# One-hot columns that are also added up, from block 1 on, in a table-lookup and interaction kernel

## The chip, the cores and the metric

The kernel runs on one core of a Trainium2 chip. The metric is the device time of one execution in microseconds (us); three runs before the change gave 458.08, 462.0 and 456.76, median 458.08.

## What is computed

```python
e = stack([tbl_f[ids[:, f]] for f in range(32)], axis=1)   # 2048 x 32 x 128, float32
z = einsum('bnd,bmd->bnm', e, e)[:, iu, ju]                # the 496 pairs n < m
h = concatenate([z, dense_ctx], axis=1)                    # 2048 x 512
h = maximum(h @ W_top1 + b_top1, 0)                        # 512 x 512
h = maximum(h @ W_top2 + b_top2, 0)                        # 512 x 256
y = h @ W_top3                                             # 2048 x 1
```

Twelve of the 32 tables have 1000 or 1250 rows. The other twenty have 1250 to 125000 rows.

## The kernel before, in words

The batch is cut into 8 blocks of 256 rows (two halves of 128). Every block needs 32 embedding rows for each batch row, and gets them in two ways.

**Gathered tables (20).** GpSimd issues one indirect DMA per table and half (L269), 320 in all, which brings 128 rows. Four of them make a group; `gathered` has 5 slots of a group, and GpSimd may fill a slot again once TensorE has turned the group that lay in it (semaphore `turned`, L266). So GpSimd can be at most 20 gathers ahead. TensorE turns a group with four transposes (L539), ScalarE copies it to `embT` (L403).

**Looked-up tables (12).** Their rows stay on chip, split in `high` and `low`, in chunks of 125 rows. VectorE compares a row of ids with the number of the chunk (L327, `is_equal`), which gives a one-hot column for each batch row: two tables at a time, 125x512, or 125x256 for the last two chunks of lookup 4, where only one of its two tables is left. TensorE multiplies the one-hot columns with the chunk (L526, four matmuls for a chunk of two tables), and ScalarE moves the sum to `embT` (L411). A block has 52 such chunks, in six lookups (0 to 5) of 8, 8, 8, 8, 10 and 10. They come in units of up to 4 chunks: VectorE signals `onehot_ready` after the last of a unit, and TensorE waits for that ahead of the unit's matmuls. `onehot` is a ring of 13 places.

**The rest.** TensorE takes the dot products of all pairs (L555), VectorE and ScalarE each move half of them out (L335, L419), they go through memory and come back as `pairs`, and TensorE runs the three layers (L565, L572, L580) for the block before.

**The order** is written out by hand for each engine, and each engine works in that order. For VectorE in block k it is (the lines from L368 on): the second unit of lookup 3 and all of lookups 4 and 5 of block k (24 chunks, called stretch A below); after the row DMA of the next block (SP queue, L230 to L232, which waits for the last one-hot of stretch A) the shift of the ids (L310) and 12 chunks of block k+1; the copy of the dots of half 0; 8 chunks; the copy of a result (L340), which waits for layer 3; 8 chunks, the last 4 of which are the first unit of lookup 3; the copy of the dots of half 1. After that stretch A of block k+1 begins. TensorE in turn goes, after the dots of half 1, through lookups 3, 4 and 5 with one turned group ahead of each, and then begins layer 1.

Of the kernel before, what the change touches and what calls it, by code (L numbers as in the profile page):

```python
# [9 lines left out]
ALU = mybir.AluOpType  # L10
ACT = mybir.ActivationFunctionType

P = 128
# [14 lines left out]
RP = 125  # L28
# [12 lines left out]

UNIT = 4
RING = 13
UNITS = [[range(c, min(c + UNIT, max(CHUNKS[2 * i:2 * i + 2]))) for c in range(0, max(CHUNKS[2 * i:2 * i + 2]), UNIT)]
         for i in range(LOOKUPS)]
UNIT_AT = [sum(len(u) for u in UNITS[:i]) for i in range(LOOKUPS + 1)]
ALL_UNITS = UNIT_AT[LOOKUPS]
UNIT_SIZES = [len(u) for units in UNITS for u in units]
PLACE_AT = [sum(UNIT_SIZES[:n]) for n in range(ALL_UNITS + 1)]
assert PLACE_AT[ALL_UNITS] % RING == 0  # L50

# [28 lines left out]
def unit_no(k, i, u):  # L80

    return ALL_UNITS * k + UNIT_AT[i] + u


def units_before(place):

    k, p = divmod(place - RING, PLACE_AT[ALL_UNITS])
    return ALL_UNITS * k + sum(at <= p for at in PLACE_AT[:-1])
# [14 lines left out]
def build(nc, ids, lookup_ids, lookup_counts, row_counts, first_rows, tables, dense, eye, w1, b1, w2, b2, w3, out):  # L103
    with ExitStack() as ctx:
        def sb(name, shape, dt=F32):
            return ctx.enter_context(nc.sbuf_tensor(name, shape, dt))
# [12 lines left out]
        row_sb = sb("row_sb", [P, NL, BS], F16)  # L119
        first_rows_sb = sb("first_rows_sb", [P, len(ALIKE)])  # L120
        onehot = sb("onehot", [P, RING, 2, BS], F32R)
        high = sb("high", [P, CHUNK_AT[NL] * P], F32R)
# [11 lines left out]
        w3_sb = sb("w3_sb", [P, C2])  # L134
        b1_sb = sb("b1_sb", [P, C1])
        b2_sb = sb("b2_sb", [P, C2])
        h2T = sb("h2T", [P, C2, BS])
        y_sb = sb("y_sb", [P, TILES])

# [136 lines left out]
        def _(dve):  # L276
# [42 lines left out]
            def make_onehots(k, i, units=slice(None)):  # L319

                for u, chunks in list(enumerate(UNITS[i]))[units]:
                    at = PLACE_AT[ALL_UNITS] * k + PLACE_AT[UNIT_AT[i] + u]
                    if at + len(chunks) > RING:
                        dve.wait_ge(onehot_used, units_before(at + len(chunks) - 1))
                    for slot, c in enumerate(chunks):
                        j0, j1 = (2 * i, 2 * i + 2) if c < CHUNKS[2 * i] else (2 * i + 1, 2 * i + 2)
                        inst = nc.vector.tensor_scalar(onehot[0:RP, (at + slot) % RING, j0 - 2 * i:2, :],  # L327
                                                       row_sb[0:RP, j0:j1, :], float(c), None, ALU.is_equal)
                    inst.then_inc(onehot_ready, 1)

            def move_dots(k, h):
# [15 lines left out]
            split_low(1)  # L347
            dve.wait_ge(rows_shifted, 1)
            make_onehots(0, 0)
            split_low(2)  # L350
            split_low(3)
            dve.wait_ge(row_loaded, DMA)
            shift([(n, max(j0, HEAD), j1) for n, (j0, j1) in enumerate(ALIKE)]).then_inc(rows_shifted, 1)
            make_onehots(0, 1)
            dve.wait_ge(rows_shifted, 2)
            for i in range(2, LOOKUPS):
                split_low(2 * i)
                split_low(2 * i + 1)
                make_onehots(0, i)
# [29 lines left out]
        def _(act):  # L389
# [16 lines left out]
            def move_looked(k, i, h):  # L406
                if h == 0:
                    act.wait_ge(onehot_used, unit_no(k, i, len(UNITS[i]) - 1) + 1)
                if k > 0:
# [103 lines left out]
        def _(pe):  # L513
            def look_up(k, i, units=slice(None), first=False):

                for u, chunks in list(enumerate(UNITS[i]))[units]:
                    if u == 0 and (not first or i >= BANKS):
                        pe.wait_ge(looked_free, LOOKUPS * k + (i - BANKS + 1))
                    pe.wait_ge(onehot_ready, ALL_UNITS * k + (UNIT_AT[i] + u + 1))
                    for slot, c in enumerate(chunks):  # L520
                        place = (PLACE_AT[UNIT_AT[i] + u] + slot) % RING
                        for j in (2 * i, 2 * i + 1):
# [219 lines left out]
```

## Time and profile before

| | |
|---|---|
| Median of three runs | 458.08 us |
| The profiled execution: its time / its span | 457.94 us / 456.1 us |
| Busy: TensorE / GpSimd / VectorE / ScalarE | 394.8 / 325.5 / 187.9 / 124.9 us |
| Mean granted TensorE clock | 0.984 |
| One-hot instructions | 416, of them 364 in blocks 1 to 7 |
| Gathers | 320, the last one begins at 426.58 us |

The page gives the busy time of each engine, the chain of work that ended last, and the costliest groups of instructions with the mean time of one. The timeline gives start and duration of each instruction, so that the distance from one start to the next (the pitch) can be read. Where one instruction begins before the one ahead has ended, the pitch and not the duration is what the engine needs for it.

### The profile page before, as it was taken

The page shows a single profiled execution, that of the slowest core. Times are in us where ns is not written, and L with a number is a line of the kernel's source. Part 1 is how long each engine was busy: PE and PEld are TensorE (multiplying, and loading weights), DVE is VectorE, ACT ScalarE, POOL GpSimd, SP SyncE. Part 2 cuts the span into 40 slices and gives each one's busy share as a digit, 9 for nine tenths or more (in the row PEclk, how much of TensorE's full clock was granted, in tenths as well). Part 3 has the DMA queues.
Part 4 walks back from the last instruction along what each step waited for, and adds up shares of the span by engine and source line. Part 5 has one row for each costly group of instructions (what it writes and reads, how often), then busy time and mean ns, then how long its engine had stood idle before and what let it go on. Part 6 is the DMA issues. An engine that isn't in the chain of part 4 may idle for free.

```text
span 456.1 us, 14884 instructions
## 1 busy us (share of the span) xinstructions
PE 394.8 (87%) x6544; PEld 360.5 (79%) x6544; DVE 187.9 (41%) x479; ACT 124.9 (27%) x259; POOL 325.5 (71%) x324
## 2 busy tenths in 40 slices
PE   0387799999799989999799979999899988999566
PEld 0387688988799879888699869998799877987455
DVE  3699473743064432753064431553145432520000
ACT  2244322222122331323222321232222322223212
POOL 4788777777777777777777777777777777777300
PEclk9999999999899999999999998999999999999799
DMA  7888631733136131633136131452327231342330
GB/s 197 217 220 222 243 108 50 145 119 98 53 101 167 46 98 52 143 116 98 52 94 170 47 98 52 111 148 57 93 60 173 80 98 52 103 89 65 90 73 6
DMA packets 53415, 49.05 MB, mean 108 GB/s; under 512 B 42796, under 2 KB 43116, under 8 KB 53256
## 3 DMA queue, kind: packets, MB, share of 16 engines
q1 hardware_dynamic: 25720, 24.48, 19.7%
q0 software_dynamic: 10240, 20.99, 17.5%
q10 hardware_dynamic: 17424, 3.17, 3.9%
q8 instruction: 19, 0.31, 0.3%
q14 instruction: 12, 0.10, 0.1%
HBM read 40.15 MB, written 8.58 MB: 107 GB/s over the span
## 4 chain that ended last, share of the span: by engine, by line
POOL 55%; issue 18%; PE 12%; DMA 7%; DVE 4%; ACT 1%; ACTq 1%; POOLq 0%; SPq 0%
POOL gathered L269 55%; PE looked L526 5%; DMA place<-tbl 4%; PE dots L555 3%; DVE low L305 2%; DVE onehot L327 1%; PE trans L539 1%; PE hidden L565 1%; DMA first_rows_sb<-first_rows 1%; DMA gathered<-tbl,rows_all 1%; ACT high L395 1%; DMA counts_sb<-row_counts 1%; ACTq L206 1%; DMA pairs<-spread 1%; PE hidden L572 0%
## 5 line engine op out<-in xcount | busy, mean ns | idle before, releaser
L269 POOL DMA_INDIRECT gathered<-tbl,rows_all x320 | 325.3, 1016 | 101.8 <-issue 96.0
L526 PE MATMUL looked<-onehot,high 125*128 125x256 f32 x816 | 208.1, 294 | 24.4 <-DVE onehot L327 24.1
L526 PE MATMUL looked<-onehot,low 125*128 125x256 f32 x816 | 201.6, 286 | 0.0
L526 PEld LDWEIGHTS looked<-onehot,high 125*128 125x128 f32 x816 | 158.7, 194 | 27.2 <-DMA eye_sb<-eye 18.7
L526 PEld LDWEIGHTS looked<-onehot,low 125*128 125x128 f32 x816 | 159.0, 195 | 0.0
L327 DVE TENSOR_SCALAR onehot<-row_sb 125x512 fp32r<-125x512 f16 (+1 forms) x416 | 149.4, 429 | 15.6 <-PE looked L526 15.4
L539 PE MATMUL trans<-eye_sb,gathered 128*128 128x128 f32 x320 | 51.4, 284 | 26.0 <-DMA gathered<-tbl,rows_all 20.1
L403 ACT COPY embT<-trans 128x512 f32<-128x512 f32 x80 | 47.1, 589 | 88.8 <-PE trans L539 62.0
L411 ACT COPY embT<-looked 128x256 f32<-128x256 f32 x96 | 33.3, 398 | 129.3 <-PE looked L526 124.3
L539 PEld LDWEIGHTS trans<-eye_sb,gathered 128*128 128x128 f32 x320 | 36.2, 144 | 34.6 <-issue 25.1
L565 PE MATMUL hidden<-pairs,place 128*128 128x256 f32 (+1 forms) x288 | 61.6, 360 | 1.7 <-DMA pairs<-spread 1.5
L555 PEld LDWEIGHTS dots<-embT 128*32 128x32 f32 x4096 | 45.8, 112 | 18.5 <-issue 11.5
L555 PE MATMUL dots<-embT 128*32 128x32 f32 x4096 | 54.4, 202 | 3.9 <-issue 2.8
L565 PEld LDWEIGHTS hidden<-pairs,place 128*128 128x128 f32 x288 | 47.7, 190 | 6.7 <-DMA pairs<-spread 1.7
L335 DVE COPY dots_sb<-dots 128x512 f32<-128x512 f32 x16 | 11.1, 692 | 97.0 <-PE dots L555 97.0
L340 DVE COPY y_sb<-hidden 128x2 f32<-128x2 f32 (+1 forms) x9 | 1.4, 159 | 105.1 <-PE hidden L580 105.1
L572 PE MATMUL hidden<-place 128*128 128x256 f32 (+1 forms) x144 | 30.7, 358 | 0.9 <-ACT place L425 0.9
L425 ACT ACTIVATE place<-hidden,b_sb 128x256 f32<-128x256 f32 (+1 forms) x36 | 16.1, 450 | 48.8 <-PE hidden L565 48.8
L572 PEld LDWEIGHTS hidden<-place 128*128 128x128 f32 x144 | 23.9, 190 | 3.5 <-ACT place L425 1.3
L310 DVE TENSOR_SCALAR row_sb<-row_sb,first_rows_sb 128x768 f16<-128x768 f16 (+3 forms) x17 | 9.9, 623 | 37.6 <-DMA row_sb<-lookup_rows 37.6
L395 ACT CAST high<-place 125x1024 fp32r<-125x1024 f32 (+1 forms) x12 | 13.1, 1102 | 22.7 <-DMA place<-tbl 18.8
L305 DVE TENSOR_TENSOR low<-place,high 125x1024 fp32r<-125x1024 f32 (+1 forms) x12 | 15.3, 1284 | 6.9 <-DMA first_rows_sb<-first_rows 4.0
(15 smaller groups left out, 39.1 us busy)
## 6 DMA issues: line engine op xcount, KB each, us to landing
spread<-dots_sb SPq DMA_DIRECT2D x62, 128.0 KB
row_sb<-lookup_rows SPq DMA_DIRECT2D x7, 768.0 KB
gathered<-tbl,rows_all POOLq DMA_INDIRECT x320
place<-tbl SPq DMA_DIRECT2D x9, 448.0 KB
pairs<-spread SPq DMA_DIRECT2D x56, 32.0 KB
pairs<-spread ACTq DMA_DIRECT2D x56, 32.0 KB
place<-tbl SPq DMA_DIRECT2D x3, 560.0 KB
place<-w SPq DMA_DIRECT2D x1, 1024.0 KB
```

The lines of the kernel that those rows point to most:

```text
L269: nc.gpsimd.indirect_dma_start(out=gathered[:, n % SLOTS, j, :], out_offset=None, in_=tables[f], in_offset=bass.IndirectOffsetOnAxis(ap=ro ...
L305: nc.vector.tensor_tensor(low[0:RP, part], raw[:, j % RAW, 0:CHUNKS[j] * P], high[0:RP, part].bitcast(F32), ALU.subtract).then_inc(low_don ...
L327: inst = nc.vector.tensor_scalar(onehot[0:RP, (at + slot) % RING, j0 - 2 * i:2, :], row_sb[0:RP, j0:j1, :], float(c), None, ALU.is_equal)
L395: nc.scalar.copy(high[0:RP, CHUNK_AT[j] * P:CHUNK_AT[j + 1] * P], raw[:, j % RAW, 0:CHUNKS[j] * P]).then_inc(high_done, 1)
L403: nc.scalar.copy(embT[:, HALVES[h], GROUP * g:GROUP * (g + 1)], trans[:].rearrange("p f b -> p b f")).then_inc(trans_free, 1)
L411: inst = nc.scalar.copy(embT[:, HALVES[h], NG + 2 * i:NG + 2 * i + 2], looked[i % BANKS][:, :, HALVES[h]].rearrange("p f b -> p b f"))
L425: nc.scalar.activation(dst[:, c, cols], hidden[u % 2][:, cols], ACT.Relu, bias=bias[:, c:c + 1]).then_inc(relu_done, 1)
L526: inst = nc.tensor.matmul(looked[i % BANKS][:, j - 2 * i, :], part[0:RP, cols], onehot[0:RP, place, j - 2 * i, :], start=(c == 0 and j == ...
L539: inst = nc.tensor.transpose(trans[:, j, :], gathered[:, n % SLOTS, j, :], eye_sb[:])
L555: inst = nc.tensor.matmul(dots[32 * s:32 * s + 32, t, :], e, e, start=True, stop=True)
L565: inst = nc.tensor.matmul(hidden[c % 2][:, cols], w1_sb[:, r, c * P:(c + 1) * P], pairs[:, r, cols], start=(r == 0), stop=(r == PLANES - 1))
L572: inst = nc.tensor.matmul(hidden[c % 2][:, cols], w2_sb[:, r, c * P:(c + 1) * P], h1T[:, r, cols], start=(r == 0), stop=(r == C1 - 1))
```

## The change

In blocks 1 to 7 the comparison that makes the one-hot columns gets a second operation and a second output: it also adds up its 512 (or 256) ones and zeros in each partition into one column of a new tile, `marks`. There are 26 such columns, used in turn. Nothing reads them. Block 0 keeps the form without the sum. The number of instructions in the program's listing, their order, the waits and the ring stay as they were.

```diff
+MARKS = 2 * RING
...
+        marks = sb("marks", [P, MARKS])
...
-                        inst = nc.vector.tensor_scalar(onehot[0:RP, (at + slot) % RING, j0 - 2 * i:2, :],
-                                                       row_sb[0:RP, j0:j1, :], float(c), None, ALU.is_equal)
+                        ones = onehot[0:RP, (at + slot) % RING, j0 - 2 * i:2, :]
+                        rows = row_sb[0:RP, j0:j1, :]
+                        if k == 0:
+                            inst = nc.vector.tensor_scalar(ones, rows, float(c), None, ALU.is_equal)
+                        else:
+                            mark = (at + slot) % MARKS
+                            inst = nc.vector.tensor_scalar(ones, rows, float(c), None, ALU.is_equal, ALU.add,
+                                                           accum_out=marks[0:RP, mark:mark + 1])
```

## Rows read from the trace of the kernel before

**Rows 1.** The page: shares of the chain that ended last, by engine.

```profile
POOL 55%; issue 18%; PE 12%; DMA 7%; DVE 4%; ACT 1%; ACTq 1%; POOLq 0%; SPq 0%
```

**Rows 2.** The waits: who waited for whom, us in total, times, longest.

```profile
POOL gathered L269 <- issue: 96.0, 315, 0.3
...
PE trans L539 <- DMA gathered<-tbl,rows_all: 20.1, 11, 3.2
...
POOL gathered L269 <- PE trans L539: 1.2, 4, 0.3
```

**Rows 3.** Stretch 60.9 to 427.6, GpSimd's gathers: length, busy us (count), clock, DMA.

```profile
60.90:427.60 366.70, 280.92 (x282) 0.99 0.37 96
```

**Rows 4.** GpSimd's timeline: start, duration, instruction, idle before it.

```profile
212.42 0.95 POOL L269 DMA_INDIRECT gathered<-tbl,rows_all  x1 [0.30 <-issue]
...
255.94 1.09 POOL L269 DMA_INDIRECT gathered<-tbl,rows_all  x1 [0.31 <-issue]
257.33 0.94 POOL L269 DMA_INDIRECT gathered<-tbl,rows_all  x1 [0.30 <-issue]
258.58 0.95 POOL L269 DMA_INDIRECT gathered<-tbl,rows_all  x1 [0.30 <-issue]
```

**Rows 5.** VectorE's timeline, one block.

```profile
199.38 1.18 DVE L310 TENSOR_SCALAR row_sb<-row_sb,first_rows_sb 128x2304 f16<-128x2304 f16 x2 [5.00 <-DMA row_sb<-lookup_rows]
200.59 4.28 DVE L327 TENSOR_SCALAR onehot<-row_sb 125x512 fp32r<-125x512 f16 x12
212.18 0.69 DVE L335 COPY dots_sb<-dots 128x512 f32<-128x512 f32 x1 [7.30 <-PE dots L555]
212.78 1.49 DVE L327 TENSOR_SCALAR onehot<-row_sb 125x512 fp32r<-125x512 f16 x4
...
228.88 0.16 DVE L340 COPY y_sb<-hidden 128x2 f32<-128x2 f32 x1 [12.76 <-PE hidden L580]
...
252.32 4.22 DVE L327 TENSOR_SCALAR onehot<-row_sb 125x512 fp32r<-125x512 f16 x12
```

**Rows 6.** The page: costliest groups, count, busy us, mean ns, idle before them.

```profile
L327 DVE TENSOR_SCALAR onehot<-row_sb 125x512 fp32r<-125x512 f16 (+1 forms) x416 | 149.4, 429 | 15.6 <-PE looked L526 15.4
```

**Rows 7.** VectorE's timeline: the head, and the first one-hots of block 1.

```profile
26.74 2.34 DVE L305 TENSOR_TENSOR low<-place,high 125x1024 fp32r<-125x1024 f32 x2
29.00 2.87 DVE L327 TENSOR_SCALAR onehot<-row_sb 125x512 fp32r<-125x512 f16 x8
...
60.10 1.44 DVE L327 TENSOR_SCALAR onehot<-row_sb 125x512 fp32r<-125x512 f16 x4
```

**Rows 8.** VectorE's timeline: dots copies after half 1, blocks 0, 3, 6.

```profile
78.97 0.69 DVE L335 COPY dots_sb<-dots 128x512 f32<-128x512 f32 x1 [6.57 <-PE dots L555]
...
235.24 0.69 DVE L335 COPY dots_sb<-dots 128x512 f32<-128x512 f32 x1 [3.41 <-PE dots L555]
...
391.76 0.69 DVE L335 COPY dots_sb<-dots 128x512 f32<-128x512 f32 x1 [3.42 <-PE dots L555]
```

**Rows 9.** TensorE's timeline: the first layer-1 matmul after lookup 5, blocks 1, 7.

```profile
94.32 0.60 PE L565 MATMUL hidden<-pairs,place 128*128 128x256 f32 x2
...
407.15 0.60 PE L565 MATMUL hidden<-pairs,place 128*128 128x256 f32 x2
```

**Rows 10.** TensorE's timeline: the end of block 0.

```profile
61.68 0.36 PE L526 MATMUL looked<-onehot,high 125*128 125x256 f32 x1
...
63.66 0.60 PE L539 MATMUL trans<-eye_sb,gathered 128*128 128x128 f32 x4
...
70.80 0.60 PE L555 MATMUL dots<-embT 128*32 128x32 f32 x46
```

**Rows 11.** TensorE's timeline: lookup 2's second unit, and the last block's gather waits.

```profile
231.88 0.39 PE L526 MATMUL looked<-onehot,high 125*128 125x256 f32 x1
...
426.90 0.66 PE L539 MATMUL trans<-eye_sb,gathered 128*128 128x128 f32 x4 [3.25 <-DMA gathered<-tbl,rows_all]
...
429.09 1.11 PE L539 MATMUL trans<-eye_sb,gathered 128*128 128x128 f32 x4 [0.75 <-DMA gathered<-tbl,rows_all]
```

## The prediction

> **What bounds the kernel now.** I read the chain of work first: more than half of it is GpSimd [rows 1]. Its waits say why: GpSimd waits for TensorE 1.2 us in all, and everything else ahead of a gather is the 0.30 us between two of them, while TensorE waits 20.1 us for gathers [rows 2]. So the gathers run back to back from block 0 to the end, and their rate sets the pace. The timeline shows two rates: a gather takes 0.94 to 0.95 us where VectorE makes no one-hots, and 1.09 us where it does (255.94 lies under the twelve one-hots that start at 252.32, 257.33 after them) [rows 4, 5]. From 60.9 us on 282 gathers take 280.92 us [rows 3]; at 0.945 each they would take 266.5. So one-hots, and a few shifts, cost GpSimd about 14 us.
>
> TensorE is close behind. From the dots copy that ends block 0 to the one that ends block 6, 312.8 us pass [rows 8], six blocks. Of the 20.1 us of gather waits 4.0 lie in the last block [rows 2, 11], so about 16.0 lie here: without them TensorE needs (312.8 - 16.0)/6 = 49.5 us for a block. GpSimd undisturbed needs 40 x 1.25 = 49.9 us [rows 4]. VectorE is the loosest engine, 149.4 us of one-hots in all [rows 6], but it works in bursts between waits, and in stretch A TensorE follows it closely.
>
> **The change, part by part.** Nothing moves; 364 one-hots get another price d, the pitch from one to the next. Now it is 0.357 us (4.28/12) [rows 5]. No row shows a summing form. Bounds: if it keeps its rate and the sum costs one more small step, 0.36 + 0.07 = 0.43. If it falls to one element a cycle, the nearest rows are the copy of 512 elements, next start after 0.60 us (212.18 to 212.78) [rows 5], and the subtraction of 1024, pitch (29.00 - 26.74)/2 = 1.13 [rows 7]. These differ by 0.53 us for 512 elements, so 0.07 us of the pitch is fixed. I take a second small step of 0.07 for writing out the sum: d = 0.67. If that step has to wait until the first is through, 0.69 us for the copy [rows 5], d is 0.76, and with the 0.16 us of a two-element copy [rows 5] 0.85. Of these I take 0.67, since consecutive instructions overlap in all rows read here. That the double rate is lost is my choice between two ends: the rows at double rate only map one stored operand.
>
> The Trainium skill (SBUF — State Buffer, "Who interferes with whom") says that a VectorE instruction in a mode with two ports and GpSimd lock each other out of a shared port pair, and that the summing form of this instruction takes no such mode. That would give d at the slow rate and free gathers together. Its "fully blocks" is more than is seen here, 0.15 us of a 0.34 us instruction [rows 4]. The skill (Vector Engine (DVE) Microarchitecture Reference, "Measured stream behaviour on trn2") gives about 75 ns fixed for each instruction; two of them make d an estimated 0.683, and the sum below 2.2 us more.
>
> *The gathers' gain.* One-hots at one element a cycle should leave gathers alone: the gather at 212.42, which begins under the 512-element copy, takes 0.95 [rows 4, 5]. That returns at most the 14 us [rows 3].
>
> *Stretch A, seven times.* It starts when TensorE has finished a block's dots (t = 0). VectorE first copies them, 0.60. Then come 24 chunks. TensorE's last wait in it is for the second unit of lookup 5: after 20 full chunks and 2 half ones (d less 256 elements, 0.27, so 0.40). Ready at 0.60 + 13.4 + 0.80 = 14.8; 0.2 until TensorE has it (the one-hots of 60.10 end at 61.54 and a pitch is 0.08 shorter than a duration; the matmul starts at 61.68 [rows 7, 10]) makes 15.0. Behind it stand this unit's 16 matmuls and 8 more at 0.12 each (16 in 61.68 to 63.66 [rows 10]), 2.9: lookups end at 17.9. Now they end at 94.32 - 78.97 = 15.35 and 407.15 - 391.76 = 15.39 [rows 8, 9], and in a block between at 15.05; I take 15.2. Delay 2.7 a block, times 7 = **+18.9**.
>
> *The end of block 0.* From 60.10 on VectorE makes 4 chunks, a copy and 12 more that TensorE waits for: 60.10 + 16 x 0.67 + 0.60 + 0.2 = 71.6, and 16 matmuls to 73.6, where 70.80 stands now [rows 7, 10]: **+2.8**.
>
> *The rest of a block at nothing.* The row DMA (5.00) and shift (1.18) [rows 5] now begin at 0.6 + 22 x 0.67 + 0.8 = 16.1, and the first unit after them is ready at 16.1 + 6.2 + 2.7 + 0.2 = 25.2; All twelve chunks are done by 30.6. The dots copy behind them begins at 212.18 now, 28.9 after the block's start (one block of 52.0 before 235.24 [rows 8]), and so at 31.6; TensorE comes to the first unit one unit and a part of dots earlier, some 3 us, at 28.6. Neither is late. After the result copy at 228.88 four chunks must be there by 231.88 [rows 5, 11], 3.0 later: 0.08 + 2.68 + 0.2 = 2.96, no slack left. The chunks after those end before the dots at 235.24 [rows 8]. The cover is thin: with d at 0.76 this place costs 0.3 in each block.
>
> *What goes.* TensorE's block without gather waits becomes 49.5 + 2.7 = 52.2, above GpSimd's 49.9. So gathers are no longer late, and all waits for them go: **-20.1**.
>
> Sum: 18.9 + 2.8 - 20.1 = +1.6. TensorE takes over as the bound at almost the old pace. The profiled execution took 457.94 us, 0.14 below the median of the three, so I forecast 457.94 + 1.6, rounded **459.6 us**.
>
> **The rivals.** One hundredth of a us in d is worth about (7 x 22 + 16) x 0.01 = 1.7 us, so d decides.
>
> 1. *The sum costs no step of its own*: d = 0.60, the copy's pitch [rows 5]. Lookups end at 0.6 + 12.0 + 0.66 + 0.2 + 2.9 = 16.35, delay 1.15, x 7 = 8.1; block 0 +1.7. Less 20.1: -10.3, **447.6 us**. TensorE's block is then 50.7, still above 49.9, so the gain stays under the 14 us. For it: sums of 1 number are little work. Against: a second output.
>
> 2. *The two steps don't overlap* (the other side): VectorE in stretch A becomes the bound. It decides from d = 0.70 on. At d = 0.76 lookups end at 0.6 + 15.2 + 0.98 + 3.1 = 19.9, delay 4.7, x 7 = 32.9; block 0 +4.2; the result place 0.3 x 6 = 2; less 20.1: +19, **477 us**. At 0.85 delay 6.6, 46.5 + 5.7 + 4 - 20.1 = +36, 494 us. Against it stand the overlaps in rows 5. The skill (VectorE: DVE Perf Modes, "Two Vector instructions with no wait between them") calls the summing form two instructions, and lets the second start unheld where the operands start in the same group of partitions, as here; a held one would give this rival.
>
> 3. *The gathers stay slowed* because any VectorE write does it: 50 x 0.67 + 0.8 = 34.3 us of one-hots a block touch some 25 gathers, 3.7 us; 49.9 + 3.7 = 53.6 against (427.6 - 60.9)/282 x 40 = 52.0 now [rows 3]: +1.6 x 7 = 11, with block 0's 2.8 **472 us**. Against it is the gather at 212.42.
>
> 4. *The rate stays double*, the change does less than its form suggests: d = 0.43. Stretch A is then not late (12.8 against 15.2); gathers are slowed over 0.43/0.357 as long, 14 x 0.2 = +2.9: **460.8 us**.
>
> **How the numbers follow.** Forecast 0.40, rival 1 0.26, rival 2 0.17, rival 3 0.11, rival 4 0.06. The measurement tells 1%, 4.6 us, from no change. The forecast's own range is d from 0.64 to 0.70, 454.5 to 465; of its 0.40 I put 0.04 below 453.5 and 0.05 above 462.7. Faster: 0.26 + 0.04 = 0.30. Same: 0.31 + 0.06 = 0.37. Slower: 0.17 + 0.11 + 0.05 = 0.33. The range for 8 in 10 reaches from rival 1 to the nearer end of rival 2: **446.5 to 477**. It leaves out the slow end of rival 2 and a little below rival 1.
>
> **What the profile would show.** One-hots of blocks 1 to 7 at about 0.69 us, pitch 0.67 with what writes the sum; VectorE busy near 149.4 + 364 x 0.33 = 270. Gathers at 0.94 to 0.95 throughout after 60 us. TensorE's waits for gathers near nothing, in their place waits for one-hots of 2 to 3 us in each stretch A, GpSimd waiting for TensorE at full slots. Lookups that end 17.9 after the dots. If d is below 0.64 or above 0.70, or if gathers still take 1.09, the forecast falls and the rival with that d or that gather holds.

## The result, and the profile after

The changed kernel takes 453.22 us (median of 6 runs, 451.11 to 453.65) against 458.13 for the kernel before: ratio 0.9866, 95% interval 0.9828 to 0.9903. It is faster by 1.0 to 1.7%, where a forecast of 459.6 us had it slower by 0.3%: inside the range of the forecast, but on the other side of the kernel before. A ratio here leaves runs out that were disturbed, a median of few runs does not, so the two can differ by a few tenths of a per cent.

The page of the changed kernel: its busy times, its chain, and the groups that answer to [rows 1] and [rows 6].

```profile
span 449.9 us, 15248 instructions
...
PE 402.4 (89%) x6544; PEld 368.0 (82%) x6544; DVE 276.7 (62%) x843; ACT 124.9 (28%) x259; POOL 311.4 (69%) x324
...
PE 61%; DVE 22%; DMA 8%; ACTq 3%; SPq 2%; ACT 2%; issue 1%
...
L335 DVE TENSOR_SCALAR_CACHE_REDUCE onehot<-row_sb 125x512 fp32r<-125x512 f16 (+1 forms) x364 | 219.0, 670 | 0.2
...
L335 DVE DVE_READ_ACCUMULATOR onehot<-row_sb 125x1 f32 x364 | 30.0, 83 | 0.0
```

GpSimd has left the chain: TensorE and VectorE hold 83% of it. Each of the 364 one-hots is now two rows, the summing form with a mean of 670 ns where the plain one had 429 [rows 6], and a read of the accumulator with 83 ns. VectorE is 89 us busier, GpSimd 14 us less busy.

GpSimd's gathers from 60.3 us on (length, busy us and count, clock, DMA), to be held against [rows 3], and two of them under summing one-hots, against [rows 4]:

```profile
60.30:413.50 353.20, 267.31 (x282) 1.00 0.39 99
```

```profile
184.30 0.95 POOL L271 DMA_INDIRECT gathered<-tbl,rows_all  x1 [0.30 <-issue]
185.55 0.94 POOL L271 DMA_INDIRECT gathered<-tbl,rows_all  x1 [0.30 <-issue]
```

The same 282 gathers take 267.3 us instead of 280.9: the 14 us that the plain one-hots cost them are back in full.

VectorE's timeline at the start of a stretch A:

```profile
180.32 0.69 DVE L343 COPY dots_sb<-dots 128x512 f32<-128x512 f32 x1 [1.23 <-PE dots L563]
180.93 0.67 DVE L335 TENSOR_SCALAR_CACHE_REDUCE onehot<-row_sb 125x512 fp32r<-125x512 f16 x1
181.53 0.08 DVE L335 DVE_READ_ACCUMULATOR onehot<-row_sb 125x1 f32 x1
181.53 0.68 DVE L335 TENSOR_SCALAR_CACHE_REDUCE onehot<-row_sb 125x512 fp32r<-125x512 f16 x1
```

The read and the next one-hot have the same start, 181.53: the pitch is 0.607 us (the twelve one-hots that start from 180.93 to 187.60 lie 0.606 apart), and the read adds nothing to it.

Who waited for whom, against [rows 2]:

```profile
PE looked L534 <- DVE onehot L332: 21.1, 4, 18.4
...
PEld looked L534 <- DVE onehot L335: 11.3, 25, 0.7
PE looked L534 <- DVE onehot L335: 7.6, 21, 1.6
...
POOL gathered L271 <- issue: 96.9, 318, 0.3
...
POOL gathered L271 <- PE trans L547: 0.3, 1, 0.3
```

The wait of TensorE for gathers, 20.1 us before, has no row any more. In its place stand 21 short ones for summing one-hots, 7.6 us. (The 21.1 us belong to block 0.) GpSimd, though off the chain, does not wait either: TensorE holds it up once, for 0.3 us, and its gathers still follow each other back to back. 353.20 us for 282 gathers make 50.1 us a block, as much as TensorE now takes (50.14, below). The two paces are level.

Where the span's 6.2 us come from can be read off the copies after the dots: of block 0 and block 6 (half 1), and both of block 7. (The times of these two executions, 457.94 and 453.4 us, differ by 4.5; the other 1.7 lie outside the span.) Before, the first two stand at 78.97 and 391.76 [rows 8], the others at

```profile
419.90 0.69 DVE L335 COPY dots_sb<-dots 128x512 f32<-128x512 f32 x1 [17.09 <-PE dots L555]
...
435.86 0.69 DVE L335 COPY dots_sb<-dots 128x512 f32<-128x512 f32 x1 [7.32 <-PE dots L555]
```

and after:

```profile
80.13 0.69 DVE L343 COPY dots_sb<-dots 128x512 f32<-128x512 f32 x1 [2.83 <-PE dots L563]
...
380.94 0.69 DVE L343 COPY dots_sb<-dots 128x512 f32<-128x512 f32 x1 [1.23 <-PE dots L563]
...
410.10 0.69 DVE L343 COPY dots_sb<-dots 128x512 f32<-128x512 f32 x1 [14.45 <-PE dots L563]
...
424.99 0.69 DVE L343 COPY dots_sb<-dots 128x512 f32<-128x512 f32 x1 [9.28 <-PE dots L563]
```

| stretch | before | after | difference | forecast |
|---|---|---|---|---|
| to the end of block 0 | 79.0 | 80.1 | +1.2 | +2.8 |
| blocks 1 to 6 | 312.8 | 300.8 | -12.0 | 6 x 2.7 - 16.0 = +0.2 |
| block 7 | 44.1 | 44.05 | 0 | 2.7 - 4.0 = -1.3 |
| from there to the end | 20.2 | 24.9 | +4.7 | 0 |

So the six blocks gained twelve, and the end gave back almost five. The changed kernel run a second time (below) shows the same: 301.1 us for the six blocks, 43.4 for block 7, 25.7 for the end.

### The profile page after: what moved, and what is told of

Its sections match the earlier page's. It is cut to its first block, busy times and chain, and to the rows that moved or that the text cites. A ratio compares the mean times of both kernels' runs of the same rounds, so it can differ in the third digit from the quotient of the medians.

```text
span 449.9 us, 15248 instructions
## 1 busy us (share of the span) xinstructions
PE 402.4 (89%) x6544; PEld 368.0 (82%) x6544; DVE 276.7 (62%) x843; ACT 124.9 (28%) x259; POOL 311.4 (69%) x324
## 4 chain that ended last, share of the span: by engine, by line
PE 61%; DVE 22%; DMA 8%; ACTq 3%; SPq 2%; ACT 2%; issue 1%
PE looked L534 25%; DVE onehot L335 16%; PE hidden L573 14%; PE dots L563 10%; PE trans L547 6%; PE hidden L580 5%; DMA place<-tbl 4%; ACTq L208 3%; DVE onehot L332 2%; SPq L208 2%; DVE low L307 2%; PE hidden L588 2%; DMA row_sb<-lookup_rows 2%; DVE dots_sb L343 1%; DMA first_rows_sb<-first_rows 1%
## 5 line engine op out<-in xcount | busy, mean ns | idle before, releaser
L271 POOL DMA_INDIRECT gathered<-tbl,rows_all x320 | 311.2, 973 | 101.7 <-issue 96.9
L534 PE MATMUL looked<-onehot,high 125*128 125x256 f32 x816 | 210.8, 296 | 28.8 <-DVE onehot L332 21.1
L335 DVE TENSOR_SCALAR_CACHE_REDUCE onehot<-row_sb 125x512 fp32r<-125x512 f16 (+1 forms) x364 | 219.0, 670 | 0.2
L573 PE MATMUL hidden<-pairs,place 128*128 128x256 f32 (+1 forms) x288 | 66.2, 383 | 1.4 <-DMA pairs<-spread 1.1
L563 PEld LDWEIGHTS dots<-embT 128*32 128x32 f32 x4096 | 47.0, 111 | 20.9 <-issue 14.2
L563 PE MATMUL dots<-embT 128*32 128x32 f32 x4096 | 55.3, 201 | 6.8 <-issue 5.7
L573 PEld LDWEIGHTS hidden<-pairs,place 128*128 128x128 f32 x288 | 52.5, 214 | 6.3 <-DMA pairs<-spread 1.6
L547 PE MATMUL trans<-eye_sb,gathered 128*128 128x128 f32 x320 | 49.6, 277 | 4.7 <-ACT embT L411 3.0
L312 DVE TENSOR_SCALAR row_sb<-row_sb,first_rows_sb 128x768 f16<-128x768 f16 (+3 forms) x17 | 10.7, 664 | 37.9 <-DMA row_sb<-lookup_rows 37.9
L335 DVE DVE_READ_ACCUMULATOR onehot<-row_sb 125x1 f32 x364 | 30.0, 83 | 0.0
```

The lines of the kernel that those rows point to most:

```text
L271: nc.gpsimd.indirect_dma_start(out=gathered[:, n % SLOTS, j, :], out_offset=None, in_=tables[f], in_offset=bass.IndirectOffsetOnAxis(ap=ro ...
L335: inst = nc.vector.tensor_scalar(ones, rows, float(c), None, ALU.is_equal, ALU.add, accum_out=marks[0:RP, mark:mark + 1])
L534: inst = nc.tensor.matmul(looked[i % BANKS][:, j - 2 * i, :], part[0:RP, cols], onehot[0:RP, place, j - 2 * i, :], start=(c == 0 and j == ...
L547: inst = nc.tensor.transpose(trans[:, j, :], gathered[:, n % SLOTS, j, :], eye_sb[:])
L563: inst = nc.tensor.matmul(dots[32 * s:32 * s + 32, t, :], e, e, start=True, stop=True)
L573: inst = nc.tensor.matmul(hidden[c % 2][:, cols], w1_sb[:, r, c * P:(c + 1) * P], pairs[:, r, cols], start=(r == 0), stop=(r == PLANES - 1))
```

## The experiments

Each kernel is compared with the kernel before on its own chip. First four that place the gain.

**The sum outside stretch A only.** In the changed kernel:

```diff
-                        if k == 0:
+                        if k == 0 or i > EARLY or (i == EARLY and u > 0):
```

> The sum is made only outside stretch A: in the 28 one-hots of a block that TensorE does not wait for closely; the 24 of stretch A stay plain. Theory L (two bounds: a gather takes 0.15 us longer under plain one-hots, TensorE loses only what stretch A gets late, and the slower of the two sets the block): stretch A ends at 15.2 us as before, TensorE's block is 49.5; GpSimd's is 49.9 plus some 7 gathers under 9 us of plain one-hots, +1.0, so 50.9 against 52.0 before: 7 x -1.1 and +1.4 for the end of block 0, about 452 us. Theory G (only the gathers count, in proportion): half of the one-hots give half of the changed kernel's gain of 4.9 us, about 455.5. Rival that the slower stretch A is harmless: as the changed kernel or worse.

Measured: 451.57 us, ratio 0.9847 (0.9769 to 0.9925). This is as theory L has it, but theory G's 455.5 us (0.992) lies just inside the interval. The gathers from 60.5 us on, and TensorE's waits for them:

```profile
60.50:417.70 357.20, 271.71 (x280) 0.99 0.37 98
```

```profile
PE trans L547 <- DMA gathered<-tbl,rows_all: 10.4, 6, 2.8
```

Half of the one-hots brought about half of the gathers' 14 us back, and half of TensorE's gather waits stayed.

**The sum in stretch A only.**

```diff
-                        if k == 0:
+                        if k == 0 or i < EARLY or (i == EARLY and u == 0):
```

> The sum is made only in stretch A, 24 one-hots of a block; the other 28 stay plain. Theory L: TensorE's block is 49.5 + 1.3 = 50.8 (lookups end at 16.5), GpSimd's 49.9 + 7 x 0.15 = 51.0: 7 x -1.0, no loss at the end of block 0, about 451 us; TensorE's gather waits shrink to a few us but do not vanish. Theory G: half of the gain, about 455.5.

Measured: 452.02 us, ratio 0.9861 (0.9773 to 0.9949). By the medians each half of the change alone gives as much as the whole; the intervals are too wide to rule theory G out. The dots copies of blocks 0 and 6 say more. A block between them takes 52.1 us before, 50.4 with the sum outside stretch A, 50.6 with it inside, and 50.1 with both: each half saves most of the 2.0 us that the whole saves. The two savings do not add up, which fits a block that is as long as the slower of two engines needs. That the whole is no faster in the end is also a matter of what follows the last dots copy: 21.7 and 19.9 us in these two traces, 24.9 with both (the tail, taken up below).

**A slower pace in the plain form.** In the kernel before, with MORE = 44 and a spare tile `more`:

```diff
+                        for a, b in ((j0, j1),) if k == 0 else [(j, j + 1) for j in range(j0, j1)]:
+                            inst = nc.vector.tensor_scalar(onehot[0:RP, (at + slot) % RING, a - 2 * i:b - 2 * i, :],
+                                                           row_sb[0:RP, a:b, :], float(c), None, ALU.is_equal)
+                            if k > 0 and a == j0:
+                                nc.vector.tensor_scalar(more[0:RP, (at + slot) % RING, :],
+                                                        row_sb[0:RP, a, 0:MORE], float(c), None, ALU.is_equal)
```

> No sum. In blocks 1 to 7 each one-hot is made as two plain instructions of 256 elements, with a third plain one of 44 elements into a spare tile between them: VectorE then needs some 0.55 us for a chunk, near the summing form's 0.607, but in the plain form all the time. Theory L: stretch A is not late (0.6 + 22 x 0.55 + 3.1 minus the half ones = 15.2), but one-hots lie over 27 us of a block instead of 18.6, so gathers are slowed half again as often: their 14 us of loss grow to about 20, and the time by 5 to 7 us, about 464. If the changed kernel's gain comes from a slower, more even VectorE and not from the form, this kernel gains too, about 453.

Measured: slower, ratio 1.0107 (1.0056 to 1.0159), which is 464 us for the 459.4 of the kernel before, as theory L has it. The profiled execution took 469.3 us, longer than those 464. VectorE and GpSimd at the start of a stretch A:

```profile
242.70 0.42 DVE L333 TENSOR_SCALAR more<-row_sb 125x44 f32<-125x44 f16 x1
...
243.37 0.17 DVE L333 TENSOR_SCALAR more<-row_sb 125x44 f32<-125x44 f16 x1
```

```profile
241.71 1.41 POOL L271 DMA_INDIRECT gathered<-tbl,rows_all  x1 [0.31 <-issue]
243.42 1.38 POOL L271 DMA_INDIRECT gathered<-tbl,rows_all  x1 [0.30 <-issue]
```

Gathers go up to 1.4 us, and 282 of them take 288 us (7 more than before). VectorE pays too: the instruction of 44 elements takes up to 0.42 us under a gather and 0.17 otherwise. A chunk takes some 0.53 us (12 of them from 240.0 to 246.4), between the plain 0.357 and the summing 0.607. So making VectorE slower and more evenly busy in the plain form gives nothing.

**The slow rate without a sum.** One-hots as a comparison of two tensors in SBUF, in the kernel before (`numbers` holds the chunk numbers):

```diff
+                            inst = nc.vector.tensor_tensor(ones, rows, numbers[0:RP, c:c + 1, None].broadcast_to(
+                                [RP, j1 - j0, BS]), ALU.is_equal)
```

> No sum. In blocks 1 to 7 the one-hot is a comparison of two tensors in SBUF (the ids, and a constant column spread over the row), which goes at one element a cycle, pitch some 0.60. If any form at that rate leaves the gathers alone (theory M), this equals the changed kernel: gathers 0.945 us, about 453. If two SBUF inputs hold up the gathers as well (theory N; gathers of 1.2 to 1.9 us lie under the subtractions of two tensors in the head of the kernel before), gathers take 1.09 or more under 31 us of one-hots a block, 22 or more of 40: GpSimd's block 53.2 or more, at least 7 x 1.2 + 1.4 = 10 us slower than before, 468 or more.

Measured: ratio 0.9878 (0.9812 to 0.9944), theory M and far from N. Gathers in a stretch A, and their sum from 60.5 us on:

```profile
231.76 0.94 POOL L271 DMA_INDIRECT gathered<-tbl,rows_all  x1 [0.30 <-issue]
233.01 1.04 POOL L271 DMA_INDIRECT gathered<-tbl,rows_all  x1 [0.30 <-issue]
```

```profile
60.50:420.60 360.10, 274.28 (x282) 1.00 0.38 97
```

Gathers run at 0.94 under this form too, but for one near the start of each burst of one-hots, which takes 1.0 to 1.45; that leaves 274.3 us, halfway. The adding is not needed: of the three forms run here, the two that need 0.60 us for 512 elements leave most gathers at 0.94, and the one that needs 0.357 does not. Whether it is the rate itself or the way these forms reach the memory, the runs do not tell apart. Why one gather in a burst is held stays open.

**TensorE out of the way.** Two kernels, the one before and the changed one, with the matmuls of the low parts left out from block 1 on:

```diff
-                                for part in (high, low):
+                                for part in ((high, low) if first else (high,)):
```

> The kernel before, with the matmuls of the low parts left out from block 1 on (the result is then less exact; this kernel is for its time only). TensorE loses 102 matmuls of 0.12 us a block, 12 us, and is no longer near the bound. Theory L: GpSimd sets the pace as before, with gathers slowed as before: the time stays within 3 us of 458, gathers of 1.09 us under one-hots. If TensorE were the bound of the kernel before, the time would fall by up to 80 us.

> The changed kernel, with the same matmuls left out. Theory L: with TensorE out of the way the whole gain of the gathers comes through, 14 us against the light plain kernel (that is 444 where that one has 458); VectorE needs 52 x 0.6 + 5 + 3, 40 us a block, and stays under 49.9. If the gathers' gain is smaller than the 14 us, or VectorE's pace sets a bound of its own, the difference stays at 5 us as in the full kernels.

Measured: 458.84 us, ratio 0.998 (0.9951 to 1.0009), for the plain one; 444.97 us, 0.9667 (0.959 to 0.9745), for the summing one. Taking 12 us of work a block from TensorE leaves the kernel before where it was, and then the sum is worth 13.9 us, all that the gathers had lost [rows 3], give or take some 4 us by the intervals. The chains by engine, plain and summing, are these:

```profile
POOL 68%; issue 21%; PE 6%; DMA 2%; ACTq 1%; ACT 0%; POOLq 0%; DVE 0%
```

```profile
POOL 45%; PE 16%; issue 16%; DVE 13%; DMA 8%; ACT 1%; ACTq 1%; POOLq 0%; SPq 0%
```

In the full kernel 9 of these 14 us are therefore lost to other bounds. The rest of the runs ask which.

**The sum where TensorE doesn't wait closely.**

```diff
-                        if k == 0:
+                        if k == 0 or (k == 1 and i < 2) or (i == EARLY and u == 1) or (i == EARLY + 1 and u == 0):
```

> The sum everywhere but where TensorE waits closely: the second unit of lookup 3 and the first of lookup 4 (8 of 52 one-hots) stay plain in every block, and lookups 0 and 1 of block 1. Theory L: with 8 plain ones ahead, the second unit of lookup 5 is ready at 0.6 + 8 x 0.357 + 10 x 0.607 + 2 x 0.34 + 2 x 0.607 + 0.2 = 11.6, before TensorE comes to it at 12.3, so stretch A ends at 15.2 as in the kernel before; GpSimd's excess is 2 gathers a block, 0.3. A block takes max(49.5, 50.2) = 50.2 against 50.8, and the end of block 0 does not lose its 1.4: 7 x 0.6 + 1.4 = 5.6 us under the changed kernel, about 448. Theory T (in the changed kernel other waits than stretch A already make up the block): within 2 us of the changed kernel.

**The loads of the last block shared out.** GpSimd's four loads count on a semaphore of their own, for which TensorE waits too.

```diff
-            load_slabs(sp, LAST, 0, 1, range(SLABS), pairs_loaded[0])
+            load_slabs(sp, LAST, 0, 1, range(0, SLABS, 2), pairs_loaded[0])
...
+            pool.wait_ge(dots_stored, BLOCKS * BLOCK_TILES * QUADS * DMA)
+            load_slabs(pool, LAST, 1, 1, range(3, SLABS, 4), pairs_pool)
...
             move_turned(LAST, 1, 4)
+            act.wait_ge(dots_stored, (half_no(LAST, 0) + 1) * QUADS * DMA)
+            act.wait_ge(layer_out, (C1 + C2) * (LAST - 1) + C1)
+            load_slabs(act, LAST, 0, 1, range(1, SLABS, 2), pairs_loaded[0])
             move_dots(LAST, 1)
...
-            load_slabs(act, LAST, 1, 1, range(1, SLABS, 2), pairs_loaded[1])
+            load_slabs(act, LAST, 1, 1, range(1, SLABS, 4), pairs_loaded[1])
```

> The changed kernel, with the loads of the last block shared out: the 16 loads of half 0, which the SP queue issues alone in 9 us, go half each by SP and ScalarE's queue; of half 1, ScalarE's 8 go half each by ScalarE's and GpSimd's queue. If the queue's 9 us are what follows the last block's gather waits (theory Q), layer 1 of half 0 starts as soon as the dots end, 1.1 us earlier, and the chain of half 1 loses about 1.8 us of ScalarE's issuing: 1 to 3 us faster than the changed kernel. If the tail is set by TensorE at half its clock (theory C), under 1 us.

**The plain form in the last block.**

```diff
-                        if k == 0:
+                        if k == 0 or k == LAST:
```

> The changed kernel, with the plain form again in the last block, where 24 one-hots are made, all in stretch A. Theory L: the gathers are 14 us ahead there and don't need their gain; stretch A is 1.3 us shorter: the time is 0 to 1.3 us less than the changed kernel's. If the last block lives from its gathers, it is 3 us longer.

**The changed kernel again.**

> The changed kernel itself once more, on the same chip as the three beside it, so that they can be compared with it: about 453, or 0.987 of the kernel before.

These four ran on one chip, against 458.9 us:

| kernel | median | ratio (95%) |
|---|---|---|
| changed, again | 452.6 | 0.9853 (0.981 to 0.9896) |
| sum in a mixed placing | 449.6 | 0.9771 (0.9714 to 0.9827) |
| plain form in the last block | 452.39 | 0.9851 (0.9809 to 0.9892) |
| loads shared out | 446.32 | 0.9736 (0.9691 to 0.9781) |

The changed kernel repeats. To within some 2 us the last block does not care which form it has; with the plain form TensorE waits 0.9 us for its last gathers, so they come only just in time. The mixed placing is 3.0 us better where 5.6 were expected, and its interval overlaps with that of the changed kernel. Its profile shows where: block 0 ends at 79.28 instead of 80.68, but a block of the middle takes 50.3 us (79.28 to 380.97 for six) where the changed kernel run beside it has 50.2. TensorE is no longer late in stretch A, and waits for gathers again:

```profile
PE trans L547 <- DMA gathered<-tbl,rows_all: 11.2, 7, 3.1
```

Both engines need about 50 us a block, so taking the lateness away hands the block back to GpSimd. This part of theory L held, but its 50.8 us for a block of the changed kernel was too long.

Sharing out the loads gave 6.3 us, more than either theory allowed. The last run of this kind separates its two halves.

> The changed kernel with only the first half of the sharing: the 16 loads of half 0 in the last block go half each by SP and ScalarE's queue; those of half 1 stay as they were. The kernel with both shared took 446.3 us against 452.6. Theory Q0 (half 0's loads were late): most of the 6.3 us is here, about 448. Theory Q1 (ScalarE's own issuing ahead of the last activations): little is here, about 452, since layer 1 of half 0 cannot start before the last dots end, 1.1 us earlier than now.

Measured: 450.79 us, ratio 0.9811 (0.9769 to 0.9853). Against 0.9853 and 0.9736, sharing half 0's loads gives about 2 us and taking half of ScalarE's issuing away from half 1 about 3.5; the intervals of neighbours overlap, so the split is rough. The changed kernel's chain at the end (start, us, what), with the rows that matter:

```profile
415.07 0.32 SPq L208
...
423.75 0.43 SPq L208
424.23 1.77 DMA pairs<-spread
...
426.04 5.75 PE hidden L573 x32
...
432.17 0.45 ACTq L208
...
435.33 0.46 ACTq L208
...
435.83 0.63 ACT h2T L433 x2
```

SP issues 16 loads from 415.07 to 424.2, one after another, and layer 1 waits for the last. Then ScalarE issues 8 loads for half 1, 432.17 to 435.8, ahead of two activations that layer 3 of half 0 waits for. With the loads shared, layer 1 of half 1 begins at 433.69, where it begins at 437.51 in the changed kernel:

```profile
431.88 1.76 DMA pairs<-spread
...
433.69 3.85 PE hidden L579 x32
437.56 0.38 ACT place L436
```

**Both improvements at once.**

> Both at once: the mixed placing of the sum and the shared loads of the last block. They act in different places (stretch A and the end of block 0; the last block and the tail), so the gains should add: 3.0 us of the mixed kernel and 6.3 of the shared loads, against 452.6 of the changed kernel, about 443.5, 0.967 of the kernel before. If an earlier last block only waits longer for its loads, about 446.

Measured: 446.94 us, ratio 0.9732 (0.9692 to 0.9772). They don't add, where 443.5 was expected: once the tail is shared out, the mixed placing brings nothing measurable. The 446 of the expectation's other case is what came; no run shows that the loads are what the earlier block waits for. The shared loads alone are the simplest version that beats both kernels, by 2.6% against the kernel before and by about 1.2% against the changed one.

## Why the prediction was wrong, by its own steps

**The step that failed is the price d**, and in it the "second small step of 0.07 for writing out the sum". The sum's read does take 0.08 us, but it runs beside the next one-hot; d is 0.607 and not 0.67. (The estimate of 0.683 in the prediction also counts a fixed part for each of two instructions; the measured pitch has room for one, 0.53 + 0.07.) The prediction put 1.7 us on each hundredth: 0.063 x 170 = 10.7 us, which turns +1.6 into -9.1. Rival 1, which had d at 0.60, named this with a chance of 0.26 and gave 447.6 us; the measured 453.2 lies between it and the forecast. With the right d the forecast's own sum would have given 448.8 us. So the time came as near to the forecast as it did, within 1.4%, because other terms were off the other way: that part is luck.

**The formulas behind it held for stretch A and the end of block 0.** The pitch rose to that of the slower rows. With d = 0.607 the formula of stretch A gives 0.6 + 12.14 + 0.68 + 0.2 + 2.9 = 16.5 us; TensorE's first matmul of layer 1 says

```profile
96.72 0.38 PE L573 MATMUL hidden<-pairs,place 128*128 128x256 f32 x1
...
196.85 0.38 PE L573 MATMUL hidden<-pairs,place 128*128 128x256 f32 x1
```

which is 16.59 after 80.13 and 16.53 after 180.32. The end of block 0 should be 1.8 us later by the same formula, and is 1.2, with a head that was 0.5 us quicker (its first one-hot of block 1 starts at 59.63, not at 60.10). The gathers' gain of 14 us was right to a few tenths, and the light kernels show it in the time itself.

**Three terms were mis-sized or missing:** TensorE's block without gather waits, the last block, and the tail. Together they take back 3 of the 9.1 us, and leave 6.2 in the span.

The middle blocks gained 12.0 where the formula with the right d gives 6 x 1.3 - 16.0 = -8.2. TensorE's block without gather waits had been put at 49.5 us; the measured 50.14 less 1.3 of lateness is 48.8. So TensorE's pace and GpSimd's are level at 50.1, where the prediction had TensorE's 2.3 us above and GpSimd waiting at full slots; that wait is not in the trace. Part of the difference to 49.5 is the clock. The granted clock in 40 slices, before and after:

```profile
PEclk9999999999899999999999998999999999999799
```

```profile
PEclk9998999999999999999999999999999999999687
```

The kernel before had two falls to half clock among its middle blocks, and they were counted into the 49.5; a unit of 16 lookup matmuls at 274.5 took 3.6 us there, 2.2 elsewhere. The changed kernel's profiled execution has none between block 1 and the end.

In the last block the 4.0 us of gather waits were taken as gained; the block is no shorter (44.05 us). The question "what is late next" was asked for the middle blocks only. Here the dots of the last half took 8.2 us (416.77 to 424.94) where before they took 4.9, with two pauses of 2.5 and 2.1 us for which no engine is named:

```profile
420.38 1.93 PE L563 MATMUL dots<-embT 128*32 128x32 f32 x128 [2.52 <-issue]
...
424.39 0.55 PE L563 MATMUL dots<-embT 128*32 128x32 f32 x23 [2.08 <-issue]
```

In that time the SP queue issues its 16 loads of small pieces; three transfers of instructions stand in the same stretch of the DMA list. That they collide is a guess that no run set out to test. In the kernel with the loads shared, where SP issues 8 of them, the pauses are still there, 2.1 and 1.5 us.

The tail of 4.7 us more was not in the sum at all. The windows give TensorE's busy time and its granted clock, after and then before, in layer 1 of the two halves:

```profile
425.00:432.00 7.00, 5.73 (x32) 0.64 0.37 91
437.00:445.00 8.00, 7.24 (x35) 0.58 0.00 0
```

```profile
436.00:441.00 5.00, 4.10 (x32) 1.00 0.40 109
446.00:451.00 5.00, 3.87 (x33) 1.00 0.00 0
```

The 32 matmuls of each half took 5.75 and 6.77 us instead of 4.10 and 3.85, some 4.6 us together, while part of them ran at 1.2 GHz in place of 2.4. In both kernels the clock falls after the long lookups end and TensorE meets waits (before, 1.00 up to 428 and 0.57 from 428 to 436; after, 0.71 from 416 to 425). How far it falls and for how long differs from run to run. The two-input kernel, which left the loads as they were, had full clock in both stretches:

```profile
428.40:433.40 5.00, 4.10 (x32) 1.00 0.37 108
438.50:443.00 4.50, 3.84 (x32) 1.00 0.00 0
```

Its span ends 19.8 us after the last dots copy; the kernel with the sum in stretch A only had full clock there too, and 19.9 us. Before the change it was 20.2. The changed kernel run again was slow there as well, with 25.7 us:

```profile
428.25 6.25 PE L573 MATMUL hidden<-pairs,place 128*128 128x128 f32 x32 [3.11 <-DMA pairs<-spread]
...
439.88 5.44 PE L573 MATMUL hidden<-pairs,place 128*128 128x128 f32 x32 [0.30 <-issue]
```

So in these executions most of the longer tail goes with the clock and not with the loads, which all of them issue alike; each is one execution, and what makes the clock stay low in one and not in another stays open. The kernel with the loads shared ran layer 1 of its second half at full clock (3.85 us), so part of its 6.3 us may be the clock.

**The rivals.** Rival 2 (steps that don't overlap) and rival 4 (the rate stays double) fell with the first rows. Rival 3 (any write of VectorE slows the gathers) fell with the gathers at 0.94 under the summing form. The prediction's witness against it was weak: the gather at 212.42 lies under plain one-hots too, from 212.78 on [rows 5], and takes 0.95 all the same. The chance of "faster", 0.30, was too low: by the prediction's own price 0.01 us less in d turned the sign, 0.04 brought the time below 453.5, and the whole choice of d hung on one overlap.

The Trainium skill (SBUF — State Buffer, "Who interferes with whom") says that the plain `tensor_scalar` can take the port pair that VectorE shares with GpSimd, and the form that writes out its accumulator not. The traces agree: 280.9 us of gathers against 267.3, and in the kernel that kept the plain form at a slower pace both engines lost time. Its other statement there, that two SBUF inputs contend only with a GpSimd instruction that reads SBUF, fits the 274.3 us only in part. The plain one-hot of 0.34 us, which the prediction sets against the 0.15 us of delay, is in none of its rows: their pitch is 0.357 us and their mean duration 0.429 [rows 5, 6].

## What to carry to other kernels

When GpSimd's indirect DMAs are the bound, look at their duration under VectorE's bursts. If it rises there, a slower form of the VectorE instruction (here 0.607 us in place of 0.357) can give the faster kernel, provided VectorE has slack where others wait for it. Price an added instruction by the pitch it adds behind its neighbour, not by its duration, and try the forecast's sign against that one number before choosing a side. And after a bound moves, follow the last block to the end: waits that vanish there can uncover the next queue. Read the granted clock there as well.

## What the runs showed of the hardware that was not expected

- The read of the accumulator (0.08 us) starts together with the next summing one-hot and adds nothing to the pitch of 0.607 us, about that of a 512-element copy (0.60 us) [rows 5].
- The contention runs both ways: with short plain instructions back to back (the third experiment) a gather takes up to 1.41 us instead of 0.94, and a VectorE instruction of 44 elements 0.42 instead of 0.17.
- A comparison of two SBUF tensors lets nearly all gathers run at 0.94 us, but one near the start of each burst takes up to 1.45.
- Layer 1 of the last half, the same 32 matmuls, takes 3.84 us at a granted clock of 1.00 (two-input kernel) and 6.77 in a stretch at 0.58 (changed kernel), in executions whose times lie within 1% of each other.
